# Experts' first layer with W1 stationary, its weights fetched for each slot

## What was changed

`layer1` takes 128 x 128 blocks of W1 as the stationary operand and moves the 128 transposed tokens through them, so the hidden values come out with the hidden index on the partitions; `hiddenT` and the copy `hidden` are gone, and `layer2` takes the gelu's output itself. W1 is no longer held whole: for each slot SyncE reads the expert's number and fetches its 512 KB into one of two places, once the layer-1 matmuls that used that place are done. b1 is loaded with the hidden index on the partitions, by eight small strided transfers. `layer2` of a pair now comes in the same step as its `layer1`. The diff, without the list of semaphores:

```diff
--- before.py
+++ after.py
@@ -418,9 +417,9 @@
         wrm = sb("wr_mean", [G, 1])
         rstdp = sb("rstd_by_turn", [P, NT])
         GM = sb("gm", [P, CH, 32])
-        W1 = part(BIGG, 0, [P, E * CH, HID])
+        W1 = [part(BIGG, u * CH * HID, [P, CH, HID]) for u in range(2)]
         W2 = part(BIGU, 0, [P, E * HJ, D])
-        B1 = part(FW, 0, [P, E * HID])
+        B1 = part(FW, 0, [P, E, HJ])
         B2 = part(TMP, 0, [P, E * D])
         lT = part(TMP, 0, [P, 4, P])
         LA = part(FW, 4096, [P, NT, E])
@@ -464,7 +463,6 @@
         ys = part(YW, 0, [P, 2, D])
         ysT = part(YW, 512, [P, 2, D])
         hb = part(YW, 1024, [P, 2, HID])
-        hT = part(YW, 2048, [P, 2, HID])
         res = part(YW, 3072, [P, 2, D])
         ob = part(YW, 3584, [P, 2, D])
 
@@ -573,12 +571,12 @@
                              bass.AP(tensor=ext_d.tensor, offset=n * P, ap=[[1, P], [EXT, H], [1, KEYS]])).then_inc(s.ld_near, 16)
 
             sp.wait_ge(s.dn_ps, NT)
-            sp.dma_start(W1.rearrange("p (e c) h -> p e c h", e=E),
-                         a["L1_ffn_W1"].rearrange("e (c p) h -> p e c h", p=P)).then_inc(s.ld_w, 16)
             sp.dma_start(W2.rearrange("p (e c) h -> p e c h", e=E),
                          a["L1_ffn_W2"].rearrange("e (c p) h -> p e c h", p=P)).then_inc(s.ld_w, 16)
             sp.wait_ge(s.kbd_sb, 1)
-            sp.dma_start(B1, row(a["L1_ffn_b1"].rearrange("e h -> (e h)")).to_broadcast([P, E * HID])).then_inc(s.ld_b, 16)
+            for e in range(E):
+                sp.dma_start(B1[:, e, :], a["L1_ffn_b1"][e].rearrange("(j p) -> p j", p=P),
+                             allow_slow_non_contiguous=True).then_inc(s.ld_b, 16)
             rows_t = rows_d.rearrange("(t p) c -> p t c", p=P)
             for n, (b, e) in enumerate(ROW_PARTS):
                 if n == 1:
@@ -586,6 +584,14 @@
                     sp.dma_start(B2, row(a["L1_ffn_b2"].rearrange("e h -> (e h)")).to_broadcast([P, E * D])).then_inc(s.ld_b, 16)
                 sp.wait_ge(s.ln_row, n + 1)
                 sp.dma_start(rows_t[:, b:e, :], X[:, b:e, :]).then_inc(s.row_stored, 16)
+
+            sp.wait_ge(s.slots_sb, 1)
+            for n in range(NS):
+                if n >= 2:
+                    sp.wait_ge(s.h_ps, n - 1)
+                e = sp.value_load(EXPS[0:1, n:n + 1], min_val=0, max_val=E - 1)
+                sp.dma_start(W1[n % 2].rearrange("p (a c) h -> p a c h", a=1),
+                             a["L1_ffn_W1"][ds(e, 1)].rearrange("a (c p) h -> p a c h", p=P)).then_inc(s.ld_w1[n % 2], 16)
 
         @block.gpsimd
         def _(pool):
@@ -1667,20 +1673,18 @@
                               ALU.mult).then_inc(s.place_sb, 1)
             def shares():
                 dve.wait_ge(s.owner_ps, 2)
-                sh = pb[6][:, 0:KINDS * NS].rearrange("p (k n) -> p k n", n=NS)
+                sh = pb[4][:, 0:KINDS * NS].rearrange("p (k n) -> p k n", n=NS)
                 c.link(dve.tensor_copy(coef_s, sh[:, 0, :]))
                 c.link(dve.tensor_tensor(coef_s, coef_s, sh[:, 1, :], ALU.add))
                 c.link(dve.tensor_tensor(coef_s, coef_s, sh[:, 2, :], ALU.add))
-            dve.wait_ge(s.ld_b, 16 * 2)
+            dve.wait_ge(s.ld_b, 16 * (E + 1))
 
             def bias1(u, i):
                 e = dve.value_load(EXPS[0:1, ds(2 * i + u, 1)], min_val=0, max_val=E - 1)
                 dve.wait_ge(s.h_ps, 2 * i + u + 1)
-                dve.tensor_tensor(hb[:, u, :], pb[2 + u], B1[:, ds(e * HID, HID)], ALU.add).then_inc(s.hb_sb, 1)
-
-            def hidden(u, i):
-                dve.wait_ge(s.hT_ps, 2 * i + u + 1)
-                dve.tensor_copy(hT[:, u, :], pb[4 + u]).then_inc(s.hT_sb, 1)
+                dve.tensor_tensor(hb[:, u, :].rearrange("p (j n) -> p j n", j=HJ), pb[2 + u].rearrange("p (j n) -> p j n", j=HJ),
+                                  B1.rearrange("p e j -> p (e j)")[:, ds(e * HJ, HJ)].unsqueeze(2).to_broadcast([P, HJ, P]),
+                                  ALU.add).then_inc(s.hb_sb, 1)
 
             def result(u, i, first=False):
                 row = rb[u][:, ds(i, 1), :].rearrange("p a c -> p (a c)")
@@ -1693,33 +1697,24 @@
                 dve.scalar_tensor_tensor(res[:, u, :], pb[6 + u][:, 0:D], coef_s[:, ds(2 * i + u, 1)], ob[:, u, :],
                                          ALU.mult, ALU.add).then_inc(s.res_sb, 1)
 
-            def step(i, now, prev, first=False):
+            def step(i, now, first=False):
 
                 for u in now:
                     bias1(u, i)
-                for u in prev:
-                    result(u, i - 1, first)
+                if first:
+                    shares()
                 for u in now:
-                    hidden(u, i)
+                    result(u, i, first)
             dve.sem_inc(s.res_sb, 2)
-            for u in range(2):
-                bias1(u, 0)
-            shares()
-            for u in range(2):
-                hidden(u, 0)
-            c.enter(0, 2)
-            step(1, (0, 1), (0, 1), True)
+            c.enter(0, 5)
+            step(0, (0, 1), True)
             c.leave(1)
-            with dve.Fori(2, NP) as i:
-                c.enter(i - 2, 2)
-                step(i, (0, 1), (0, 1))
-            c.leave(NP - 2)
-            c.enter(0, 3)
-            bias1(0, NP)
-            result(0, NP - 1)
-            hidden(0, NP)
-            result(1, NP - 1)
-            result(0, NP)
+            with dve.Fori(1, NP) as i:
+                c.enter(i - 1, 2)
+                step(i, (0, 1))
+            c.leave(NP - 1)
+            c.enter(0, 1)
+            step(NP, (0,))
             c.leave(1)
 
         @block.tensor
@@ -2224,9 +2219,8 @@
             ins.then_inc(s.owner_ps, 1)
             idle_work(pb[2], 12)
             pe.wait_ge(s.slots_sb, 1)
-            pe.wait_ge(s.ld_w, 16 * 2)
-
-            W1f = W1.rearrange("p n h -> p (n h)")
+            pe.wait_ge(s.ld_w, 16)
+
             W2f = W2.rearrange("p n h -> p (n h)")
 
             def inputs(u, i):
@@ -2234,60 +2228,46 @@
                 transposed(pb[u], ys[:, u, :], s.ysT_ps)
 
             def layer1(u, i):
-                e = pe.value_load(EXPS[0:1, ds(2 * i + u, 1)], min_val=0, max_val=E - 1)
+                pe.wait_ge(s.ld_w1[u], 16 * (i + 1))
                 pe.wait_ge(s.ysT_sb, 2 * i + u + 1)
-                for ci in range(CH):
-                    ins = mm(pb[2 + u], ysT[:, u, ci * P:(ci + 1) * P], W1f[:, ds(e * (CH * HID) + ci * HID, HID)],
-                             ci == 0, ci == CH - 1)
+                for j in range(HJ):
+                    for ci in range(CH):
+                        ins = mm(pb[2 + u][:, j * P:(j + 1) * P], W1[u][:, ci, j * P:(j + 1) * P],
+                                 ysT[:, u, ci * P:(ci + 1) * P], ci == 0, ci == CH - 1)
                 ins.then_inc(s.h_ps, 1)
-
-            def hiddenT(u, i):
-                pe.wait_ge(s.gelu_sb, 2 * i + u + 1)
-                for j in range(HJ):
-                    ins = pe.transpose(pb[4 + u][:, j * P:(j + 1) * P], hb[:, u, j * P:(j + 1) * P], ident[:, :])
-                ins.then_inc(s.hT_ps, 1)
 
             def layer2(u, i):
                 e = pe.value_load(EXPS[0:1, ds(2 * i + u, 1)], min_val=0, max_val=E - 1)
                 pe.wait_ge(s.res_sb, 2 * i + u + 1)
-                pe.wait_ge(s.hT_sb, 2 * i + u + 1)
+                pe.wait_ge(s.gelu_sb, 2 * i + u + 1)
                 for j in range(HJ):
-                    ins = mm(pb[6 + u][:, 0:D], hT[:, u, j * P:(j + 1) * P], W2f[:, ds(e * (HJ * D) + j * D, D)],
+                    ins = mm(pb[6 + u][:, 0:D], hb[:, u, j * P:(j + 1) * P], W2f[:, ds(e * (HJ * D) + j * D, D)],
                              j == 0, j == HJ - 1)
                 ins.then_inc(s.eo_ps, 1)
 
-            def step(i, now, nxt, prev, hidden=None):
+            def shares():
+                pe.wait_ge(s.place_sb, 2)
+                for t in range(NT):
+                    ins = mm(pb[4][:, 0:KINDS * NS], AT_ROW[:, t, :], SHARE[:, t, :], t == 0, t == NT - 1)
+                ins.then_inc(s.owner_ps, 1)
+
+            def step(i, now, nxt, first=False):
 
                 for u in now:
                     layer1(u, i)
                 for u in nxt:
                     inputs(u, i + 1)
-                for u in prev:
-                    layer2(u, i - 1)
-                for u in hidden or now:
-                    hiddenT(u, i)
+                if first:
+                    shares()
+                for u in now:
+                    layer2(u, i)
             for u in range(2):
                 inputs(u, 0)
-            for u in range(2):
-                layer1(u, 0)
-            for u in range(2):
-                inputs(u, 1)
-            pe.wait_ge(s.place_sb, 2)
-            for t in range(NT):
-                ins = mm(pb[6][:, 0:KINDS * NS], AT_ROW[:, t, :], SHARE[:, t, :], t == 0, t == NT - 1)
-            ins.then_inc(s.owner_ps, 1)
-            hiddenT(0, 0)
-            layer1(0, 1)
```

(18 more changed lines are left out.)

## What the kernel has to compute

```python
B, T, E, C, H, G = (2, 512, 8, 256, 512, 16)
x = hidden_states.reshape(-1, c)
...
gates = jax.nn.softmax(logits, axis=1)
scores = jnp.max(gates, axis=1)
idx = jnp.argmax(gates, axis=1)
h = jnp.einsum('nc,ech->neh', x, W1) + b1[None]
h = jnp.take_along_axis(h, idx[:, None, None], axis=1)[:, 0, :]
h = jax.nn.gelu(h, approximate=False)
o = jnp.einsum('nh,ehc->nec', h, W2) + b2[None]
o = jnp.take_along_axis(o, idx[:, None, None], axis=1)[:, 0, :]
o = o * scores[:, None]
```

## Baseline

| | before |
|---|---|
| median of 3 runs | 457.54 us (456.7 to 459.47) |
| profiled execution, its own time | 459.09 us |
| its span in the profile | 457.3 us |
| TensorE (PE) busy | 409.7 us, 90% |
| VectorE (DVE) busy | 330.0 us, 72% |
| ScalarE (ACT) busy | 248.5 us, 54% |
| PE's share of the chain that ended last | 63% |
| mean granted TensorE clock | 0.951 of full speed |

### One profiled run, no edit

One profiled execution on the slowest core, in us unless ns is written; L12 is line 12 of the kernel. 1 busy time (PEld: TensorE's weight loads), 2 busy tenths in 40 slices (PEclk: granted clock), 3 DMA queues, 4 the chain that ended last, 5 costly groups with the idle time before them and its releaser, 6 DMA issues.

```text
span 457.3 us, 7513 instructions
## 1 busy us (share of the span) xinstructions
PE 409.7 (90%) x2440; PEld 295.6 (65%) x2441; DVE 330.0 (72%) x693; ACT 248.5 (54%) x419; POOL 132.3 (29%) x158
## 2 busy tenths in 40 slices
PE   8998899999997219999999999999789799999993
PEld 7887644444445119888877877787566476767762
DVE  3999984359999998864677999888674365555652
ACT  3563665469998993421487776777324323324210
POOL 5614155000000350421098000200327355351222
PEclk9999999999998757999999999999977899999998
DMA  7920000000002002200099200110402212120000
GB/s 232 302 4 0 1 3 0 0 0 0 0 0 63 1 0 68 44 0 1 32 383 404 103 1 2 40 56 1 161 25 81 60 54 66 52 62 33 27 21 0
DMA packets 27984, 27.25 MB, mean 60 GB/s; under 512 B 12171, under 2 KB 24146, under 8 KB 27699
## 3 DMA queue, kind: packets, MB, share of 16 engines
q1 hardware_dynamic: 25747, 21.73, 14.6%
q0 software_dynamic: 2208, 5.14, 3.8%
HBM read 22.64 MB, written 5.15 MB: 61 GB/s over the span
## 4 chain that ended last, share of the span: by engine, by line
PE 63%; DVE 13%; ACT 6%; issue 3%; another core or an unknown queue 1%; POOL 1%; DMA 1%; DVEq 0%; ACTq 0%; POOLq 0%
PE quad L1728 29%; PE bank L1728 25%; PE bank L2053 4%; ACT tmp L944 2%; PE bank L2247 2%; DVE mx L1554 2%; DVE big_g L1552 1%; ACT big_u L939 1%; DVE big_g L1555 1%; ACT big_u L791 1%; DVE amZ L1333 1%; DVE amU L1339 1%; PE quad L1772 1%; PE bank L2085 1%
## 5 line engine op out<-in xcount | busy, mean ns | idle before, releaser
L1728 PE MATMUL quad<-yT,ffn_w 128*128 (+1 forms) x128 | 56.3, 593 | 0.0
L1728 PE MATMUL bank<-big_u,yT 128*128 x184 | 43.4, 390 | 3.6 <-DVE yT L1683 3.3
L791 ACT ACTIVATE big_u<-bank 77x512 f32<-77x512 f32 (+2 forms) x72 | 38.9, 592 | 12.7 <-PE bank L2053 11.9
L1094 ACT ACTIVATE yT<-yT 128x512 f32<-128x512 f32 x23 | 14.5, 630 | 55.9 <-DVE yT L1679 51.1
L1728 PEld LDWEIGHTS quad<-yT,ffn_w 128*128 128x128 f32 x128 | 24.0, 190 | 29.5 <-issue 28.3
L1728 PE MATMUL quad<-big_g,yT 128*128 x92 | 41.7, 594 | 0.5 <-ACT yT L791 0.5
L1728 PEld LDWEIGHTS bank<-big_u,yT 128*128 128x128 f32 x184 | 35.2, 196 | 9.1 <-issue 4.5
L768 POOL DMA_INDIRECT out<-yT,k_blockdiag x23 | 23.3, 1013 | 55.3 <-DVE yT L1693 46.8
L2053 PE MATMUL bank<-ident,big_g 128*77 128x128 f32 x256 | 34.5, 278 | 0.6 <-ACT big_u L791 0.3
L1679 DVE TENSOR_TENSOR yT<-quad,ffn_w 128x512 f32<-128x512 f32 x23 | 15.9, 692 | 24.2 <-PE quad L1728 22.2
L1728 PE MATMUL quad<-ffn_w,big_u 128*128 128x256 f32 x144 | 31.5, 380 | 0.1
(11 more groups left out here) (345 smaller groups left out, 938.3 us busy)
## 6 DMA issues: line engine op xcount, KB each, us to landing
big_g<-in_L_ffn_W SPq DMA_DIRECT2D x1, 4096.0 KB, 14.5
big_u<-in_L_ffn_W SPq DMA_DIRECT2D x1, 4096.0 KB, 25.2
x_rows<-in_x SPq DMA_DIRECT2D x4, 512.0 KB, 7.2
ffn_w<-in_L_ffn_b SPq DMA_DIRECT2D x1, 2048.0 KB, 25.7
tmp<-bias_by_distance SPq DMA_DIRECT2D x2, 616.0 KB, 5.7
token_rows<-x_rows SPq DMA_DIRECT2D x1, 1032.0 KB, 5.0
tmp<-in_L_ffn_b SPq DMA_DIRECT2D x1, 1024.0 KB, 4.6
tmp<-in_L_ffn_w_gate SPq DMA_DIRECT2D x1, 768.0 KB, 6.9
```

What stands on the lines that cost most here:

```text
L791: act.activation(out_, in_, ACT.Copy, **k).then_inc(done, 1)
L1094: act.activation(hb[:, u, :], hb[:, u, :], ACT.Gelu).then_inc(s.gelu_sb, 1)
L1728: return pe.matmul(out_, lhsT=lhsT, rhs=rhs, start=first, stop=last)
```

## Forecast, written ahead of the run

The prediction took TensorE as the limit, busy for 78.00 of 80 us; -9 us in the steady part, +1.8 at the end and +1 at the start made -6 us, so 451 us, with 8 chances in 10 between 444 and 463.

## Measured

Slower: a run takes 0.73% more time than it did.

The changed kernel takes 462.12 us (median of 32 runs, 458.84 to 463.49) where the kernel before takes 458.86 us beside it: a ratio of 1.0073, 95% interval 1.0058 to 1.0088. It is slightly slower. The profiled execution took 460.95 us, with a span of 459.2 us.

A forecast was written before the change was run, and what follows sets the result against it.

The forecast's parts named there:

- The pair before takes 8.6 us: Stretch where the change acts, kernel before: 336 TensorE records at 36 a pair make 9.3 pairs in 80 us, 8.6 us each.
- the rival: Fetch of W1 takes 7.5 us from release to landing; pair 9.3 us, kernel 467 us; slower by over 1%: 0.24.
- W1 stationary needs no more time than before: Layer 1 of two slots: 32 records of 128 columns take 3.65 us, against 3.69 us for eight of 512.
- The forecast of 0.9 us: Each pair of slots loses about 0.9 us, with the transposes gone and layer 1 keeping its columns.
- The steady part gains 9 us: Over the 10 pairs of the steady part, about 0.9 us less for each pair: minus 9 us.
- The fetch of W1 hides, with little to spare: Between layer 1 of slot n and slot n + 2: fetch takes 4.5 to 5 us, about 5.9 us available.
- The last slot pays 1.8 us: At the end, the last slot's bias and gelu have no layer 2 beside them: 1.8 us added with hand-overs.
- The start pays about 1 us: At the start, the first two fetches of W1 run beside the first gather: perhaps 1 us added.
- The strongest way to slower was a fetch of 7.5 us: W1 fetch queues with gathers and scatters; pair 9.3 us, 0.7 us more; kernel 467 us; slower by over 1%: 0.24.

## Afterwards

### Why the prediction was wrong

The prediction was 451 us, with a range of 444 to 463 us and faster by over 1% as the likeliest case. Measured were 462.12 us against 458.86 us: slower by 0.7%, 11 us above the forecast. The time lies just inside the range only because the range was wide; the direction was wrong.

**The cause.** The change cuts TensorE's work in a pair of slots from 8.20 to 7.46 us, but puts `layer2` of a pair directly behind its own `layer1`, so that an exchange with VectorE and ScalarE has only the transposes and one `layer2` beside it. In four of the pairs in which GpSimd gathers token rows, TensorE's signals for the second slot (the semaphores that tell the other engines that a result is there) reach VectorE and ScalarE about 1.6 us after the end of the matmuls, where 0.15 us is usual. `layer2` then waits, and these pairs take 8.75 us. With the gathers of the loop left out, together with the waits for them, and everything else of the change kept, the kernel took 455.64 us (0.9909 of the kernel before) and the pairs took about 7.5 us. Each against the kernel before that ran beside it, that is 3.26 us more with the gathers (462.12 - 458.86) and 3.97 us less without (455.64 against 459.61): they cost the changed kernel 7.2 us, and turn a gain of 0.9% into a loss of 0.7%. In the kernel before the pairs take 8.20 us with gathers and without. The order is what makes the late signals cost time: with all but two fetches of W1 taken away the kernel took 462.25 us in the new order, and 453.72 us with `layer2` put back one pair later, as in the kernel before.

**Step by step.**

- *The pair before takes 8.6 us.* It was worked out from the number of records in 80 us (360 to 440), a stretch that begins with 2.0 us of idle time and in which the first pair's `layer2` takes 5.20 us in place of 3.62, the granted clock being 0.70 from 362 to 367 us. The timeline has 8.20 us from one pair to the next. The base was 0.4 us too high. The forecast time didn't rest on it, only the time that a fetch of W1 would have to hide in and the price of the rival.
- *W1 stationary needs no more time than before.* Nearly. Filler matmuls of the same shape took 0.228 us each at the lower clock (0.51 granted from 341 to 348 us), so half of that at the full clock and 3.65 us for a pair; 3.73 us were measured, where the eight long records took 3.60. From its start to the start of the next operation `layer1` takes 3.57 us in place of 3.43 us, and the transposes that are gone had taken 0.88 us (424.45 to 425.33): 0.88 - 0.14 = 0.74 us less for a pair. The forecast of 0.9 us came without a working; its own terms, 1.04 us of transposes and 3.65 us in place of 3.69, give 1.08 us.
- *The steady part gains 9 us.* This is the step that failed: it took it that a pair is as long as its TensorE work, and put the wait of `layer2` for its gelu at nothing. Ten pairs at 0.74 us are 7.4 us, and five pairs with gathers gave back 0.5 us once and 1.3 us four times, 5.7 us together. What was left of the 9 us is 1.7 us.
- *The fetch of W1 hides, with little to spare.* Right for the kernel as changed: with all fetches but two taken away it took 462.25 us, the same. It is right only because the new order is slack. With the old order put back and the fetches kept, the kernel took 460.80 us, as `layer1` then waited up to 1.67 us for W1; without the fetches too, 453.72 us. The fetch waits for the same late signal and lands 3.7 us after its issue, where 4.5 to 5 us had been estimated. So the fetch costs nothing in the changed kernel, but stands in the way of the old order: 7.1 us (460.80 - 453.72).
- *The last slot pays 1.8 us.* Right: TensorE idles 1.75 us before its last `layer2`. With the old order put back there is no such gap.
- *The start pays about 1 us.* Too little, and not for the reason given, which was the first fetches running beside the first gather. The twelve gathers ahead of the loop hold TensorE's signals until 360.2 us in both kernels. By then the kernel before had done `layer1` of four slots and `inputs` of three pairs; the changed one, at whose head `layer2` waits for a gelu, `layer1` of two slots, `inputs` of two pairs and `layer2` of one slot. By the rows' durations that is 3.6 + 0.44 - 1.73 = 2.3 us behind; this is an estimate.
- *The strongest way to slower was a fetch of 7.5 us.* The wrong rival. The fetches were fast enough, and what lengthened the pairs was a wait on late signals from TensorE. In the loop of the kernel before no signal of a second slot's `layer1` is late; ahead of its loop there is a sign: VectorE waits there until 360.25 us for matmuls whose rows end at 353.89 us.

The sum with the measured terms: -7.4 + 5.7 + 1.75 + 2.3 = +2.4 us, where the end of the last matmul in the profiled executions moved from 449.57 to 451.43 us, 1.9 us.

What stays open is why a gather delays TensorE's signals, and why 16 short records for a slot suffer from it where 4 long ones don't. That the gathers do it was shown twice. With none in the loop no signal there was late. With eight ahead of the loop in place of twelve, VectorE's bias of the first pair's second slot came at 355.68 in place of 360.28 us; that kernel took 461.45 us (1.0055), as more pairs then had gathers in them. GpSimd's scatters, the same operation, don't do it by themselves: they were kept where the gathers were left out, and one that began 0.37 us before the end of a first slot's records left its bias at 0.15 us. Whether it is the issue of a gather or its traffic wasn't told apart, and the rows don't settle when it begins to act: in the kernel before with `layer1` in blocks of 128 columns, one late signal belongs to matmuls that end at 388.02 us, 0.29 us ahead of the row of the gather. That the shape matters was shown once: the kernel before with its `layer1` cut into blocks of 128 columns took 465.26 us (1.0126), its signals up to 2.4 us late. That edit also adds 12 matmul records and as many weight loads for a slot, and the run doesn't tell the two apart.

### What to carry to other kernels

Removing work from the bounding engine pays only as long as the exchanges beside it keep their cover; where one change removes work and also shortens the distance between producer and consumer, cost the two separately, and look at the longest signal delay in the trace, not at the typical one. A producer's busy row says when it computed, not when the others learned of it: compare its end with the start of an engine that waits for nothing else. And where a buffer is refilled on a signal of its reader, the fetch inherits each delay of that signal: with the old order put back, `layer1` waited up to 1.67 us for W1 with its two places (a third place wasn't tried).

### What the runs showed of the hardware

- VectorE started 0.15 us after the modelled end of the TensorE record that it waited for as a rule, and mostly 1.6 to 2.4 us after it when GpSimd issued a gather beside the end of a dense run of matmuls on 128 columns, with no pause on TensorE itself (0.8 to 1.4 us in some pairs). In the run of twelve gathers signals of both kernels were held for over 5 us, until about 360.2 us. Beside scatters alone they came at 0.15 us.
- Float32 matmuls with 128 stationary and 128 moving columns, each with a load of its own, went at 3.73 us for 32 records, against 3.60 us for 8 records of 512 columns, at the full clock. The weight loads have rows of 0.2 us on average, longer than the 0.11 us from one matmul record to the next, and yet the 32 records took only 4% longer from start to start (3.57 against 3.43 us).
- A fetch of 512 KB whose address comes from a register landed 3.7 us after its issue, as the wait of the matmul for it shows, in a stretch (360 to 400 us) with 157 GB/s of traffic in all.
